# VectorE's pairs of output-weight low halves and the y operations beside them change places in the common step

## The chip, the cores and the metric

The kernel runs on the 8 cores of one Trainium2 chip. The metric is the device time of the slowest core in microseconds (us). Every core does the same work on its own half of one sequence, so the cores don't wait for each other.

## The reference

The input is 4 sequences of 512 tokens with 512 features. The layer is, in order:

- an adaptive layer norm: `h = layernorm(x) * (1 + ca) + sa`, where ca, sa and the gate ga come from a small vector c;
- an SSD (Mamba-2) block: `proj = h @ in_proj_w.T` gives a gate (8192), x (8192), B and C (8 groups x 128 each) and dt (128 heads). x, B and C pass a causal convolution of four taps and SiLU. Per head, `y = y_intra + y_inter + D * x`: y_intra is the decay-weighted product of C, B and x inside a tile, y_inter the product of C with the state carried in;
- `g = y * silu(gate)`, an RMS norm over each group of 1024 channels, and `g @ out_w.T`;
- a residual with gate ga, a second layer norm, a base product with 8 LoRA experts (top 2), and a second residual.

## The kernel before

Each core owns 256 tokens (two tiles of 128) of one sequence and computes the 256 ahead of them as a prefix for the state. The 8 groups of 1024 channels are the steps. For a group g the projection makes ten blocks of 128 channels, (g, 0) for B, (g, 1) for C, (g, 2) to (g, 9) for x. T = 2g and T = 2g + 1 are its two tiles, h = 0 and 1 its halves of 8 heads, q = 0 to 3 its quarters.

Products are made in float16 with a high and a low half of each operand, three matmuls for one (lines 480 to 482). A weight arrives by DMA as float32 in one of five raw slots. ScalarE writes its high half (`split_hi`, line 984), and VectorE its low half (`split_lo`, line 1472). Kind "x" is the weights of a projection block pair, "g" the gate's, "o" the output product's. A piece of kind "x" or "g" is one instruction of 128x1024; a piece of kind "o" is two of 128x512, a pair, with a scale of norm weights per partition. SyncE loads a raw slot again after that.

Every engine has its order written out by hand, one call below another, and waits on semaphores inside each call. The loop `for g in range(4)` is the common step; its body is in each engine's own list, and the steps after it are written out on their own. The calls that matter here:

- VectorE: `tap` (line 1480, three taps of the convolution after ScalarE's first, a block in PSUM and z in SBUF); `prefix_x`, `x_dt`, `x_skip`, `x_weighted` (lines 1487, 1495, 1506, 1515, out of TensorE's transposes of x); `weigh` (1523); `y_inter` (1530): yin from the inter product in PSUM, scaled by a decay; `y_all` (1536): g_sb plus the intra product in PSUM; `tile_state` (1541); `gT_rest` (1545): gT_lo out of the transposes of g; `accumulate` (1556).
- GpSimd: `y_sum` (2254) adds yin into g_sb, and waits for y_all and y_inter of the same (T, h); `gate_product` (2261) multiplies by the gate's SiLU; `s_rest` (2247), `x_rest` (2229), `mask` (2235), `scale_state` (2242), `rms` (2267, 2270).
- TensorE: `project`, `gate`, `out_product` (lines 480 to 482 with wx, wg, wo); `inter` (601), which claims the one bank sbank and so waits until the product before it in that bank was read; `intra` (lines 480 to 482 with s_hi); `prefix_transposes` and `own_transposes` (566); `g_transposes` (620); `scores` (580); `prefix_state` (587). Transposes and scores share two banks in turn, by the list XFILL: `claim_x` waits for the reader of the bank's content two entries before. For prefix_transposes(g+2, 0) that is gT_rest(2g+2, 1), by the words "TG.3.1 TO.2.1 ..." and "TG.2.1 TO.2.0 TP.2.0" of the list.

VectorE's order around the second and third place, before the change:

```
                y_inter(2 * g + 2, 1)
                y_all(2 * g + 2, 1)
                split_lo("o", g + 1, 2)
...
                y_all(2 * g + 3, 0)
                x_dt(g + 2, 0)
                x_skip(g + 2, 0)
                y_inter(2 * g + 3, 0)
                split_lo("o", g + 1, 3)
                tap(g + 2, 6, 1)
                gT_rest(2 * g + 2, 1)
```

Of the kernel before, what the change touches and what calls it, by code (L numbers as in the profile page):

```python
# [98 lines left out]
def build(nc, x_in, w_in, wdt_in, conv_in, small_in, d_in, nw_in, bb_in, c_in, out):  # L99
    with ExitStack() as ctx:  # L100
# [141 lines left out]
        def spread(ap, n, w):  # L242
            return ap.unsqueeze(2).to_broadcast([P, n, w])

        def by(ap, n):
            return ap.rearrange("p (h n) -> p h n", n=n)

        def conv_w(g, j, k):
            o = (g * NA + j) * 5 + k
            return conv_c[:, o:o + 1]  # L250

        def width(j):
            return MT * P + CPAD if j == JC else L

        def blk_no(g, j):
            return g * NA + j
# [7 lines left out]
        def decay_cols(m, lo, n):  # L264
            return cols[:, 3 * m + 1, lo:lo + n]

        def wait_pos(eng, s, n):
            if n > 0:
                eng.wait_ge(s, n)

        def piece_no(p):
            return {"x": NPAIR, "g": 4, "o": 4}[p[0]] * p[1] + (p[2] if p[0] != "g" else 2 * p[2] + p[3])
# [23 lines left out]
        def proj_bank(p):  # L296
            return proj[PPOS[p] % NPB]

        def x_bank(p):
            return xbk[XPOS[p] % NXB]  # L300

        def piece_parts(p):
            r = raw[:, PIDX[p] % NR, :]
            if p[0] == "x":
                s = (p[1] * NPAIR + p[2]) % NXP
                return [(wx_hi[:, s].rearrange("p b k n -> p (b k n)"), wx_lo[:, s].rearrange("p b k n -> p (b k n)"), r, WS)]
            if p[0] == "g":
                u, k = (2 * p[1] + p[2]) % NWG, slice(2 * p[3], 2 * p[3] + 2)
                return [(wg_hi[:, u, k, :].rearrange("p k n -> p (k n)"), wg_lo[:, u, k, :].rearrange("p k n -> p (k n)"), r, WS)]
            res = []  # L310
            for i in range(2):
                k = 2 * p[2] + i
                res.append((wo_hi[:, k, :], wo_lo[:, k, :], r[:, i * D:(i + 1) * D], nw64[:, p[1] * XB + k:p[1] * XB + k + 1]))
            return res
# [1150 lines left out]
        def _(dve):  # L1465
            V = nc.vector

            def split_lo(*p):
                dve.wait_ge(hi_done[p[0]], piece_no(p) + 1)
                parts = piece_parts(p)  # L1470
                for q, (hi, lo, r, scale) in enumerate(parts):
                    ins = V.scalar_tensor_tensor(lo, r, scale, hi, op0=ALU.mult, op1=ALU.subtract)  # L1472
                    if q == len(parts) - 1:
                        ins.then_inc(lo_done[p[0]], 1)

            def tap(g, j, s):
                n, w = blk_no(g, j), width(j)
                dve.wait_ge((t0_done, t1_done, t2_done)[s - 1], n + 1)
                zv = z[:, n % 3, s:w]
                V.scalar_tensor_tensor(zv, proj_bank(("A", g, j))[:, 0:w - s], conv_w(g, j, 3 - s), zv, op0=ALU.mult, op1=ALU.add).then_inc((t1_done, t2_done, t3_done)[s - 1], 1)  # L1480

            def prefix_x(g, q):
                u = 2 * g + q // 2
                dve.wait_ge(tp_done, 4 * g + q + 1)
                dve.wait_ge(cols_done, 3)
                wait_pos(dve, ps_done, u - NXU + 1)
                V.tensor_tensor(by(xpre[:, u % NXU, q % 2].rearrange("p t n -> p (t n)"), HP), by(x_bank(("TP", g, q))[:, :], HP),
                                spread(pw[:, 4 * g + q].rearrange("p t n -> p (t n)"), PT * HQ, HP), ALU.mult).then_inc(xp_done, 1)
# [9 lines left out]
            def x_skip(g, q):  # L1498
                u, n = 2 * g + q // 2, 4 * g + q
                dve.wait_ge(to_done, n + 1)  # L1500
                dve.wait_ge(d_ld, 16)
                if u >= NGU:
                    b, f = divmod(u - NGU, 2)
                    dve.wait_ge(tg_done, 2 * (MT * b + MT - 1) + f + 1)
                    dve.wait_ge(sq_done, 2 * (MT * b + MT - 1) + f + 1)
                V.tensor_tensor(by(g_sb[:, u % NGU, q % 2].rearrange("p m n -> p (m n)"), HP), by(x_bank(("TO", g, q))[:, :], HP),
                                spread(dsk[:, n, :], MT * HQ, HP), ALU.mult).then_inc(xd_done, 1)
# [17 lines left out]
            def y_inter(T, h):  # L1525
                g, m = divmod(T, MT)
                u = 2 * T + h
                dve.wait_ge(in_done, u + 1)
                wait_pos(dve, add_done, u - 1)
                V.tensor_tensor(by(yin[:, h, :], HP), by(sbank[:, :], HP), spread(decay_cols(m, g * HG + h * HH, HH), HH, HP), ALU.mult).then_inc(yi_done, 1)  # L1530

            def y_all(T, h):
                dve.wait_ge(ia_done, 2 * T + h + 1)
                dve.wait_ge(xd_done, 4 * (T // MT) + 2 * h + 2)
                v = g_half(T, h)
                V.scalar_tensor_tensor(v, by(ybank[:, :], CQ), 1.0 / (SS * XS), v, op0=ALU.mult, op1=ALU.add).then_inc(ya_done, 1)  # L1536
# [400 lines left out]
            for g in range(4):  # L1937
                tap(g + 2, 0, 3)
                y_inter(2 * g + 2, 0)
                prefix_x(g + 1, 3)  # L1940
                y_all(2 * g + 2, 0)
                split_lo("o", g + 1, 1)
                x_dt(g + 1, 3)
                tap(g + 2, 1, 1)
                split_lo("x", g + 2, 2)
                tap(g + 2, 1, 2)
                weigh(2 * g + 3, 0)
                tap(g + 2, 1, 3)
                x_skip(g + 1, 3)
                tap(g + 2, 2, 1)  # L1950
                tap(g + 2, 2, 2)
                x_weighted(g + 1, 3)
                weigh(2 * g + 3, 1)
                tap(g + 2, 3, 1)
                tap(g + 2, 2, 3)
                tap(g + 2, 3, 2)
                split_lo("x", g + 2, 3)
                tap(g + 2, 3, 3)
                y_inter(2 * g + 2, 1)
                y_all(2 * g + 2, 1)  # L1960
                split_lo("o", g + 1, 2)
                tap(g + 2, 4, 1)
                tap(g + 2, 4, 2)
                gT_rest(2 * g + 2, 0)
                tap(g + 2, 4, 3)
                tap(g + 2, 5, 1)
                tile_state(g + 1, 1)
                tap(g + 2, 5, 2)
                tap(g + 2, 5, 3)
                y_all(2 * g + 3, 0)  # L1970
                x_dt(g + 2, 0)
                x_skip(g + 2, 0)
                y_inter(2 * g + 3, 0)
                split_lo("o", g + 1, 3)
                tap(g + 2, 6, 1)
                gT_rest(2 * g + 2, 1)
                y_all(2 * g + 3, 1)
                x_weighted(g + 2, 0)
                prefix_x(g + 2, 0)
                split_lo("g", g + 2, 0, 0)  # L1980
                y_inter(2 * g + 3, 1)
                split_lo("x", g + 2, 4)
                split_lo("g", g + 2, 0, 1)
                accumulate(2 * g + 2)
                tap(g + 2, 6, 2)
                prefix_x(g + 2, 1)
                tap(g + 2, 6, 3)
                weigh(2 * g + 4, 0)
                weigh(2 * g + 4, 1)
                split_lo("g", g + 2, 1, 0)  # L1990
                split_lo("x", g + 3, 0)
                gT_rest(2 * g + 3, 0)
                tap(g + 2, 7, 1)
                gT_rest(2 * g + 3, 1)
                tap(g + 2, 7, 2)
                tap(g + 2, 7, 3)
                split_lo("g", g + 2, 1, 1)
                tap(g + 2, 8, 1)
                x_dt(g + 2, 1)
                split_lo("x", g + 3, 1)  # L2000
                tap(g + 2, 8, 2)
                tap(g + 2, 9, 1)
                x_skip(g + 2, 1)
                tap(g + 2, 8, 3)
                x_weighted(g + 2, 1)
                x_dt(g + 2, 2)
                tap(g + 2, 9, 2)
                accumulate(2 * g + 3)
                tap(g + 2, 9, 3)
                x_skip(g + 2, 2)  # L2010
                x_weighted(g + 2, 2)
                prefix_x(g + 2, 2)
                tile_state(g + 2, 0)
                tap(g + 3, 0, 1)
                split_lo("o", g + 2, 0)
                tap(g + 3, 0, 2)
# [496 lines left out]
```

## Time and profile before

| | |
|---|---|
| median of 3 runs | 593.79 us (592.57 to 595.45) |
| profiled execution, its own time | 592.58 us |
| its span on the slowest core (core 0) | 590.8 us (583.9 to 590.8 over the cores) |
| mean granted TensorE clock, core 0 | 0.991 of full speed |
| TensorE matmul busy | 543.3 us, 92% |
| VectorE busy | 546.9 us, 93% |
| ScalarE busy | 456.3 us, 77% |
| GpSimd busy | 332.1 us, 56% |

The span is from the first to the last instruction of one execution; the time lies 1.8 us above it. Busy time is the sum of an engine's instructions. In an order of time, an instruction's start is set against the next one's start on the same engine, since the recorded durations overlap by some 0.08 us on VectorE and by more on TensorE. A bracket at a row's end is the idle time before it and the instruction that ended it. "PE" is TensorE, "DVE" VectorE, "ACT" ScalarE, "POOL" GpSimd.

The loop's four steps run from about 145.5 to 401.1 us, 63.9 us each.

### The profile page before, as it was taken

How to read it: one execution, taken by the hardware profiler on the slowest of the kernel's cores; microseconds unless marked ns; L12 is line 12 of the kernel's file. 1: busy time of each engine (PE TensorE's matmuls, PEld its weight loads, DVE VectorE, ACT ScalarE, POOL GpSimd, SP SyncE). 2: the span in 40 equal slices, each digit the busy share in tenths (PEclk: the TensorE clock that was granted, in tenths of full speed). 3: DMA queues.
4: the chain of work that ended last, by engine and by line, in shares of the span. 5: the costliest groups of instructions: out<-in, count | busy, mean ns of one | idle time of the engine just before them, and what ended most of it. 6: DMA issues, size and time to landing. Idle time of an engine off the chain costs nothing.

```text
span 590.8 us, 9732 instructions; the slowest of 8 cores (583.9 to 590.8 us)
## 1 busy us (share of the span) xinstructions
PE 543.3 (92%) x3217; PEld 288.4 (49%) x3217; DVE 546.9 (93%) x779; ACT 456.3 (77%) x838; POOL 332.1 (56%) x249
## 2 busy tenths in 40 slices
PE   2778999899999999999999999999999998979786
PEld 1434554445555455445555555555545554535343
DVE  6778989899999989998999999999999999999774
ACT  1577997989879787979698887978697996658531
POOL 2236697855475636554656547563654585435831
PEclk9978999999999999999999999999999999999999
DMA  7845134465334632553334533442543343344400
GB/s 245 212 160 216 38 107 99 167 216 198 108 109 142 214 108 86 188 178 117 112 127 151 188 108 107 144 179 107 214 148 104 125 178 126 108 143 179 142 1 36
DMA packets 24369, 83.18 MB, mean 141 GB/s; under 512 B 3072, under 2 KB 3584, under 8 KB 24320
## 3 DMA queue, kind: packets, MB, share of 16 engines
q1 hardware_dynamic: 24032, 82.56, 42.0%
q8 instruction: 26, 0.43, 0.3%
q14 instruction: 23, 0.19, 0.1%
q10 hardware_dynamic: 288, 0.00, 0.0%
HBM read 81.90 MB, written 0.66 MB: 140 GB/s over the span
## 4 chain that ended last, share of the span: by engine, by line
DVE 41%; PE 20%; issue 13%; ACT 11%; POOL 7%; DMA 6%; SPq 1%; DVEq 0%; ACTq 0%; POOLq 0%
DVE z L1480 11%; DVE wo_lo L1472 6%; DMA raw<-in_w 5%; PE bank L480 5%; PE bank L481 5%; PE bank L482 5%; ACT dec L1049 4%; DVE wg_lo L1472 4%; DVE dec L1523 4%; DVE wx_lo L1472 2%; DVE gT_lo L1545 2%; DVE yin L1530 2%; DVE g_sb L1536 2%; POOL raw L2280 2%; POOL s_lo L2247 1%
## 5 line engine op out<-in xcount | busy, mean ns | idle before, releaser
L1480 DVE SCALAR_TENSOR_TENSOR z<-bank,conv_c,z 128x511 f32<-128x511 f32 (+3 forms) x240 | 168.8, 715 | 6.1 <-ACT z L993 4.2
L480 PE MATMUL bank<-hT_hi,wx_hi 128*128 128x512 f16 (+1 forms) x320 | 119.5, 373 | 5.6 <-DVE z L1480 3.5
L481 PE MATMUL bank<-hT_lo,wx_hi 128*128 128x512 f16 (+1 forms) x320 | 119.2, 372 | 0.0
L482 PE MATMUL bank<-hT_hi,wx_lo 128*128 128x512 f16 (+1 forms) x320 | 119.0, 372 | 0.0
L2254 POOL TENSOR_TENSOR g_sb<-g_sb,yin 128x512 f32<-128x512 f32 x32 | 54.5, 1703 | 93.0 <-DVE g_sb L1536 54.5
L993 ACT ACTIVATE z<-bank,conv_c 128x512 f32<-128x512 f32 x80 | 60.2, 753 | 46.5 <-PE bank L482 46.5
L2247 POOL TENSOR_TENSOR s_lo<-dec,s_hi 128x1024 f16<-128x1024 f32 x32 | 74.3, 2323 | 24.0 <-ACT s_hi L1057 23.8
L1049 ACT ACTIVATE dec<-dec,cols 128x128 f32<-128x128 f32 x256 | 76.6, 387 | 0.2
L2229 POOL TENSOR_TENSOR x_lo<-xdt,x_hi 128x512 f16<-128x512 f32 x32 | 41.2, 1288 | 52.6 <-ACT x_hi L1031 52.6
L1472 DVE SCALAR_TENSOR_TENSOR wo_lo<-raw,nw,wo_hi 128x512 f16<-128x512 f32 x56 | 61.0, 1129 | 0.0
L1472 DVE SCALAR_TENSOR_TENSOR wx_lo<-raw,wx_hi 128x1024 f16<-128x1024 f32 x40 | 51.1, 1278 | 3.7 <-ACT wx_hi L984 3.7
L480 PE MATMUL bank<-wg_hi,hT_hi 128*128 128x512 f16 x128 | 49.5, 387 | 3.6 <-DVE z L1480 3.6
L480 PE MATMUL bank<-wo_hi,gT_hi 128*128 128x512 f16 x128 | 48.5, 379 | 3.9 <-DVE gT_lo L1545 3.8
L984 ACT ACTIVATE wx_hi<-raw 128x1024 f16<-128x1024 f32 x40 | 41.9, 1049 | 11.9 <-DMA raw<-in_w 11.9
L480 PEld LDWEIGHTS bank<-hT_hi,wx_hi 128*128 128x128 f16 x320 | 31.7, 99 | 37.1 <-DVE z L1480 5.2
L481 PE MATMUL bank<-wg_lo,hT_hi 128*128 128x512 f16 x128 | 49.5, 387 | 0.0
L482 PE MATMUL bank<-wg_hi,hT_lo 128*128 128x512 f16 x128 | 49.5, 387 | 0.0
L482 PEld LDWEIGHTS bank<-hT_hi,wx_lo 128*128 128x128 f16 x320 | 31.6, 99 | 35.4 <-issue 1.9
L481 PE MATMUL bank<-wo_lo,gT_hi 128*128 128x512 f16 x128 | 48.5, 379 | 0.0
L482 PE MATMUL bank<-wo_hi,gT_lo 128*128 128x512 f16 x128 | 48.5, 379 | 0.0
L2261 POOL TENSOR_TENSOR g_sb<-g_sb,sg 128x512 f32<-128x512 f32 x32 | 47.7, 1494 | 0.8
L1015 ACT ACTIVATE xc<-z 128x512 f32<-128x512 f32 x64 | 39.4, 623 | 9.2 <-DVE z L1480 9.1
(187 smaller groups left out, 1237.4 us busy)
## 6 DMA issues: line engine op xcount, KB each, us to landing
raw<-in_w SPq DMA_DIRECT2D x119, 512.0 KB, 4.3
dec<-cum_dram SPq DMA_DIRECT2D x32, 512.0 KB, 4.6
xpre<-in_x SPq DMA_DIRECT2D x4, 256.0 KB, 4.4
raw<-in_x SPq DMA_DIRECT2D x2, 256.0 KB, 3.9
out<-xc SPq DMA_DIRECT2D x2, 256.0 KB, 2.1
S<-in_wdt SPq DMA_DIRECT2D x1, 256.0 KB, 11.5
raw<-in_w SPq DMA_DIRECT2D x1, 256.0 KB, 2.9
raw<-in_bb SPq DMA_DIRECT2D x1, 256.0 KB, 3.5
```

The lines of the kernel that those rows point to most:

```text
L480: mm(out_ap, ah, bh, start=(k == 0), stop=False)
L481: mm(out_ap, ah, bl, start=False, stop=False)
L482: last = mm(out_ap, al, bh, start=False, stop=(k == n_k - 1))
L984: ins = A(hi, r, ACT.Copy, scale=scale)
L993: A(z[:, n % 3, 0:w], proj_bank(("A", g, j))[:, 0:w], ACT.Identity, bias=conv_w(g, j, 4), scale=conv_w(g, j, 3)).then_inc(t0_done, 1)
L1049: r = A(v, v, ACT.Exp, bias=cols[:, 3 * (T % MT), c:c + 1], scale=-1.0)
L1472: ins = V.scalar_tensor_tensor(lo, r, scale, hi, op0=ALU.mult, op1=ALU.subtract)
L1480: V.scalar_tensor_tensor(zv, proj_bank(("A", g, j))[:, 0:w - s], conv_w(g, j, 3 - s), zv, op0=ALU.mult, op1=ALU.add).then_inc((t1_done, t2 ...
L2229: G.tensor_tensor(x_lo[:, g % 2, q, :], xdt[:, n % NXD, :], x_hi[:, g % 2, q, :], ALU.subtract).then_inc(xlo_done, 1)
L2247: G.tensor_tensor(s_lo[:, h, :], dec[:, u % ND, :], s_hi[:, h, :], ALU.subtract).then_inc(slo_done, 1)
L2254: G.tensor_tensor(v, v, by(yin[:, h, :], CQ), ALU.add).then_inc(add_done, 1)
L2261: G.tensor_tensor(v, v, by(sg[:, h, T % NSG, :], CQ), ALU.mult).then_inc(gm_done, 1)
```

## The change

In the body of VectorE's common step, which runs four times, `split_lo("o", g + 1, q)` for q = 1, 2, 3 moves up: for q = 1 ahead of y_all(2g+2, 0), for q = 2 ahead of y_inter(2g+2, 1) and y_all(2g+2, 1), for q = 3 ahead of y_inter(2g+3, 0). The other engines' lists, and VectorE's lists before and after the loop, stay as they are.

```diff
--- before.py
+++ after.py
@@ -1938,8 +1938,8 @@
                 tap(g + 2, 0, 3)
                 y_inter(2 * g + 2, 0)
                 prefix_x(g + 1, 3)
+                split_lo("o", g + 1, 1)
                 y_all(2 * g + 2, 0)
-                split_lo("o", g + 1, 1)
                 x_dt(g + 1, 3)
                 tap(g + 2, 1, 1)
                 split_lo("x", g + 2, 2)
@@ -1956,9 +1956,9 @@
                 tap(g + 2, 3, 2)
                 split_lo("x", g + 2, 3)
                 tap(g + 2, 3, 3)
+                split_lo("o", g + 1, 2)
                 y_inter(2 * g + 2, 1)
                 y_all(2 * g + 2, 1)
-                split_lo("o", g + 1, 2)
                 tap(g + 2, 4, 1)
                 tap(g + 2, 4, 2)
                 gT_rest(2 * g + 2, 0)
@@ -1970,8 +1970,8 @@
                 y_all(2 * g + 3, 0)
                 x_dt(g + 2, 0)
                 x_skip(g + 2, 0)
+                split_lo("o", g + 1, 3)
                 y_inter(2 * g + 3, 0)
-                split_lo("o", g + 1, 3)
                 tap(g + 2, 6, 1)
                 gT_rest(2 * g + 2, 1)
                 y_all(2 * g + 3, 1)
```

## Rows read from the trace of the kernel before

**Rows 1.** Table of stretches, first and last common step; engines' busy us (instructions), clock, DMA.
```profile
145.50:209.40 63.90, 63.25 (x393) 33.72 (x390) 62.68 (x85) 54.14 (x99) 36.32 (x26) 1.00 0.42 141
...
337.20:401.10 63.90, 63.25 (x393) 33.71 (x390) 62.09 (x84) 54.63 (x101) 36.31 (x26) 1.00 0.38 132
```

**Rows 2.** TensorE's waits from 140 to 400 us: total, times, longest (us).
```profile
PE bank L566 <- DVE gT_lo L1545: 2.3, 4, 0.6
```

**Rows 3.** Order of time, TensorE, 235.5 to 243 us: start, us, engine, line, operation.
```profile
235.64 0.60 PE L566 MATMUL bank<-ident,xc 128*128 128x128 f32 x4
236.08 1.02 PE L601 MATMUL bank<-S,CT 128*128 128x512 f32 x2
236.94 0.38 PE L480 MATMUL bank<-wg_hi,hT_hi 128*128 128x512 f16 x1
...
240.23 1.10 PE L601 MATMUL bank<-S,CT 128*128 128x512 f32 x2
241.91 0.63 PE L566 MATMUL bank<-ident,xc 128*128 128x128 f32 x4 [0.58 <-DVE gT_lo L1545]
```

**Rows 4.** Order of time, VectorE, 185 to 250 us.
```profile
206.93 1.40 DVE L1472 SCALAR_TENSOR_TENSOR wo_lo<-raw,nw,wo_hi 128x512 f16<-128x512 f32 x2
208.25 1.52 DVE L1480 SCALAR_TENSOR_TENSOR z<-bank,conv_c,z 128x510 f32<-128x510 f32 x2
...
214.97 0.49 DVE L1480 SCALAR_TENSOR_TENSOR z<-bank,conv_c,z 128x259 f32<-128x259 f32 x1 [0.47 <-ACT z L993]
216.41 1.23 DVE L1472 SCALAR_TENSOR_TENSOR wx_lo<-raw,wx_hi 128x1024 f16<-128x1024 f32 x1 [0.95 <-ACT wx_hi L984]
...
219.07 0.48 DVE L1480 SCALAR_TENSOR_TENSOR z<-bank,conv_c,z 128x257 f32<-128x257 f32 x1
219.47 0.68 DVE L1506 TENSOR_TENSOR g_sb<-bank,dsk 128x512 f32<-128x512 f32 x1
...
227.92 2.42 DVE L1472 SCALAR_TENSOR_TENSOR wo_lo<-raw,nw,wo_hi 128x512 f16<-128x512 f32 x2
230.27 1.52 DVE L1480 SCALAR_TENSOR_TENSOR z<-bank,conv_c,z 128x511 f32<-128x511 f32 x2
...
236.28 0.69 DVE L1495 TENSOR_TENSOR xdt<-bank,dtx 128x512 f32<-128x512 f32 x1
236.88 0.68 DVE L1506 TENSOR_TENSOR g_sb<-bank,dsk 128x512 f32<-128x512 f32 x1
237.48 0.68 DVE L1530 TENSOR_TENSOR yin<-bank,cols 128x512 f32<-128x512 f32 x1
238.08 2.42 DVE L1472 SCALAR_TENSOR_TENSOR wo_lo<-raw,nw,wo_hi 128x512 f16<-128x512 f32 x2
240.43 0.74 DVE L1480 SCALAR_TENSOR_TENSOR z<-bank,conv_c,z 128x511 f32<-128x511 f32 x1
241.09 0.68 DVE L1545 SCALAR_TENSOR_TENSOR gT_lo<-bank,gT_hi 128x512 f16<-128x512 f32 x1
```

**Rows 5.** Order of time, GpSimd, 200 to 275 us.
```profile
218.61 1.28 POOL L2261 TENSOR_TENSOR g_sb<-g_sb,sg 128x512 f32<-128x512 f32 x1
...
228.09 1.71 POOL L2254 TENSOR_TENSOR g_sb<-g_sb,yin 128x512 f32<-128x512 f32 x1 [4.04 <-DVE g_sb L1536]
229.75 1.54 POOL L2235 TENSOR_SCALAR_AFFINE_SELECT dec<-dec 128x1024 f32<-128x1024 f32 x1
...
232.51 2.13 POOL L2247 TENSOR_TENSOR s_lo<-dec,s_hi 128x1024 f16<-128x1024 f32 x1
234.60 1.09 POOL L2235 TENSOR_SCALAR_AFFINE_SELECT dec<-dec 128x1024 f32<-128x1024 f32 x1
238.31 1.64 POOL L2254 TENSOR_TENSOR g_sb<-g_sb,yin 128x512 f32<-128x512 f32 x1 [2.63 <-DVE yin L1530]
```

**Rows 6.** Order of time, ScalarE, 200 to 275 us.
```profile
232.54 1.32 ACT L984 ACTIVATE wo_hi<-raw,nw 128x512 f16<-128x512 f32 x2
...
254.47 0.60 ACT L1074 ACTIVATE gT_hi<-bank 128x512 f16<-128x512 f32 x1 [0.31 <-PE bank L620]
```

## The prediction

> **What bounds the kernel now.** I read the table of stretches first, because the share of the whole span mixes start, steps and end. In the four common steps, 63.90 us each (the rows are the first and the last), TensorE is busy for 63.25 us [rows 1]: there the time is TensorE's, VectorE's 62.1 to 62.7 us come close, and ScalarE and GpSimd have room. So a change on VectorE is worth only what TensorE now loses by waiting for VectorE.
>
> Next I read TensorE's waits over these steps. One line holds all of them: the transposes of line 566 wait four times for VectorE's gT_lo, 2.3 us in total [rows 2]; the other cores answer the same. TensorE's order of time shows what one costs. An inter product normally takes 0.86 us to the next start (236.08 to 236.94); inter(2g+3, 1) starts at 240.23, and prefix_transposes(g+2, 0) only at 241.91, not at 240.23 + 0.86 = 241.09 [rows 3]. That is 0.82 us lost in each step (0.58 us of it is what the row books as idle, since ends are modelled): 4 x 0.82 = 3.3 us. The transposes claim the bank of g_transposes(2g+2, 1), which is free once gT_rest(2g+2, 1) has read it.
>
> Then VectorE, back from that gT_rest. It starts at 241.09 and ends at 241.77, 0.14 us ahead of the transposes. Ahead of it VectorE is busy without a gap: x_dt 236.28, x_skip 236.88, y_inter 237.48, the pair 238.08, a tap 240.43 [rows 4]. The x_dt at 236.28 itself can't come sooner: TensorE's own_transposes(g+2, 0) run at 235.64, the next product starts at 236.08 [rows 3], and the last transpose has to end.
>
> In this stretch one entry is too long. The pair at 238.08 keeps VectorE for 240.43 - 238.08 = 2.35 us, as does the one at 227.92 (to 230.27), while the pair of the same shape at 206.93 takes 208.25 - 206.93 = 1.32 us [rows 4]. All twelve pairs of the change (three in each step) are of the slow kind, with 2.42 or 2.43 us for two. What differs is GpSimd: its addition g_sb + yin starts right behind the y operation, at 228.09 and 238.31, just inside the pair, and takes 1.71 and 1.64 us [rows 5]; at 206.93 GpSimd has nothing to do. So the addition waits for the pair's first half to end (0.66 us by half of 1.32), runs, and holds back the second half: 1.03 us lost on VectorE for each pair.
>
> **The change, part by part.** No instruction is added or removed; per step three pairs go ahead of one or two y operations, so 12 pairs in four steps. No DMA is issued on VectorE; the pairs free their raw slots 0.6 to 1.2 us plus up to 1.03 us earlier, so SyncE's loads can only start sooner. Each pair needs its high half from ScalarE: the latest is place three's, done at 232.54 + 1.32 = 233.86, 3.6 us ahead of its new start [rows 6]. No new wait there.
>
> Now the y operation is late instead, by one pair. As the addition starts only behind it, the pair runs with GpSimd idle, at 1.32 us, so the y operation is 1.32 us late, and all behind both is 1.03 us early.
>
> How the addition gets on beside what follows (taps, x_dt, all with one operand from PSUM) is the cost the trace must bound. If it blocked these as it blocks the pair, the 1.03 us would come back and the gain be 0. But GpSimd's product at 218.61 (1.28 us) lies beside the tap at 219.07, and that takes the 0.48 us of its kind, followed 0.40 us later by x_skip at its usual 0.68 [rows 4, 5]. I take no cost. The Trainium skill (SBUF — State Buffer, the section on its two separate sides) says that VectorE with two SBUF inputs and GpSimd exclude each other for a whole instruction; by it the sum stays at the full 1.03 us per pair, since a tap has one input from PSUM; these rows agree.
>
> Place one (y_all and the pair before x_dt): the 1.03 us is lost at once, because VectorE already idles 0.47 us for ScalarE's tap at 214.97 and 0.95 us for wx_hi at 216.41 [rows 4]. Worth 0.
>
> Place two: behind it VectorE would be 1.03 us early, and waits again at the latest at x_dt, whose transposes TensorE runs at 235.64. Worth 0, with a small reserve ahead of x_dt. On GpSimd the addition starts at 228.09 + 1.32 = 229.4 and takes 1.2 us without its wait (now it waits for the pair's first half, to 227.92 + 0.66 = 228.58, and ends at 229.80). It ends at 230.6, 0.8 us late. The mask behind it took 1.54 us at 229.75, beside the pair's second half, and 1.09 us at 234.60 [rows 5], so it gives 0.45 us back: the rest of GpSimd's queue (the product, s_rest at 232.51, the mask at 234.60) is about 0.35 us late. s_rest ends at 235.0, and its reader, intra(2g+3, 1), runs just ahead of 240.23 [rows 3].
>
> Place three decides: x_dt 236.28, x_skip 236.88, the pair at 237.48, y_inter at 237.48 + 1.32 = 238.80 to 239.48, tap 239.40, gT_rest 240.06 to 240.74. With the 0.14 us to TensorE that is 240.88, ahead of 241.09 by 0.2 us: the stall of 0.82 us goes. y_inter is 1.32 us late, and inter(2g+3, 1), which needs its bank, starts at 240.23, 0.75 us after y_inter's new end; had the pair stayed at 2.35 us, that product would be 0.4 us late. GpSimd is free: its mask at 234.60 then ends at about 236.05, ahead of 237.48. What is late next is TensorE itself.
>
> **The sum.** Per step TensorE gains 0.82 us, and all queues follow it, because VectorE is ahead by 1.03 us: ScalarE has 9 us of room in each step's sum [rows 1], though a chain of its own runs until it waits 0.31 us for TensorE's transposes at 254.47 [rows 6]. Bounds: 0 and 4 x 1.03 = 4.1 us. I take 4 x 0.82 = 3.3 us, plus 0.2 us for smaller stalls behind, of which the 0.2 us that VectorE leads by may take something: 3.5 us. The steps that follow the loop are not changed and start that much earlier. The profiled execution took 592.58 us for a span of 590.8 us, and would come to 589.1 us; it lay 1.2 us under the median of 593.79 us, from which I forecast 593.8 - 3.5 = 590.3 us, 0.6% less. About 0.5% (3.0 us) is what a measurement of this kernel can tell from no change, so even a right mechanism may read as no change.
>
> **Rivals.**
> - *ScalarE takes over.* It runs without a break from x_head (which follows x_dt at 236.28) to 254.47, where its only slack is 0.31 us [rows 6]. If TensorE needs gT_hi of that chain at once, only 0.31 us per step stays: 4 x 0.31 = 1.2 us, 592.6 us. Against: TensorE has whole products behind these transposes before it needs that result. Chance 0.15.
> - *It doesn't do what it says.* The slow pair belongs to something other than GpSimd, or the addition blocks the tap instead: the 1.03 us stays on VectorE. 593.8 us. For: the split's slow half isn't seen alone. Against: the tap at 219.07. Chance 0.13.
> - *More is freed.* The pair's whole 1.03 us reaches TensorE, place two's reserve covers x_dt, and small stalls vanish: 4.1 us, 589.7 us. Chance 0.12.
> - *Slower.* GpSimd's queue slips behind place two until s_rest (2.13 us, 232.51) stands in front of the pair of place three. The pair then takes 2.13 + 1.32 = 3.45 us; y_inter ends at 237.48 + 3.45 + 0.68 = 241.61, and gT_rest at 237.48 + 3.45 + 0.60 + 0.66 + 0.68 = 242.87, with 0.14 at TensorE 243.0 against 241.91 now: 1.1 us per step, 4.4 us, 598.2 us. It decides once s_rest ends after 237.5, 2.8 us later than now; my count gives 0.35 us. The Trainium skill's same section says that whichever of the two starts first blocks the other fully, GpSimd as well; by it this rival is a real order of events, if a late one. Chance 0.05.
>
> **How the numbers follow.** The forecast has 0.55. Its own range is 2.7 to 4.1 us with 0.2% of measurement on either side, 588.5 to 592.3 us. The stated range adds the two smaller rivals, 588.5 to 594.4 us, and leaves out the slower one and stray readings. Faster by over 0.5%: three quarters of the forecast's 0.55, most of 0.12, little of 0.15: 0.55. Slower by over 0.5%: 0.05. Within: 0.40.
>
> **What would show it.** Right: the 12 pairs at 1.3 us to the next start, in place of 2.35; GpSimd's addition at some 1.2 us; no entry of L566 behind gT_lo in the four steps; 63.1 us from step to step; VectorE idle for longer at the tap (214.97) and new idle time ahead of x_dt. Wrong: a pair still at 2.35 us, a tap longer than 0.74 us beside the addition, inter (line 601) waiting for yin, or the line-566 wait replaced by one for ScalarE's gT_hi.

## The result, and the profile after

The changed kernel took 590.03 us against 592.61 us in the runs beside it (medians of 11 each); the ratio is 0.9955, with a 95% interval of 0.9939 to 0.9971. A second comparison, with other runs of both, gave 0.9975 (0.9952 to 0.9997). Some executions fall into a slower state, with a lower granted clock on one or both of the chip's dies (cores 0 to 3 and 4 to 7); the ratios and intervals leave them out. So it is faster, by 0.25 to 0.45%, at the edge of what a measurement of this kernel can tell. The trace tells more, because the steps repeat to 0.01 us while the cores' start varies: the first accumulate of VectorE's list that adds (line 1556) starts between 177.8 and 184.4 us in both kernels, depending on core and run.

The profiled execution took 593.72 us for a span of 591.9 us, on core 2. That is longer than the median, and the last section shows where this core lost 3.4 us behind the loop. In the four steps it agrees with the other seven.

The table of stretches of the changed kernel, core 2, first and last common step:

```profile
145.30:208.40 63.10, 63.06 (x389) 33.79 (x387) 59.91 (x85) 54.27 (x100) 33.38 (x26) 1.00 0.45 142
334.60:397.70 63.10, 63.06 (x391) 33.79 (x387) 59.29 (x84) 54.56 (x101) 33.38 (x26) 1.00 0.39 134
```

A step is 63.1 us in place of 63.9 [rows 1], and TensorE is busy for all but 0.04 us of it. VectorE's busy time fell from 62.1 to 59.3 us in the last step, GpSimd's from 36.3 to 33.4: no instruction was saved, both had been waiting inside their instructions. From one accumulate(2g+2) to the next a step is 63.11 us on each of the eight cores, before 63.90. From accumulate(1), the last ahead of the loop, to accumulate(9), the last of the loop, it is 246.7 us on every core where it was 249.9: 3.2 us, four times 0.79. That would be a ratio of 0.9946. The first comparison's interval holds that, the second's doesn't, so the whole kernel may have gained less there than its four steps; why is not shown.

TensorE's waits from 140 to 400 us, where the kernel before had four for 2.3 us [rows 2], are gone; the view has its two heading lines and nothing below:

```profile
core 2 of [0, 1, 2, 3, 4, 5, 6, 7], span 591.9 us
engine line waited for: us in total, times, longest us
```

TensorE's order of time around the transposes of line 566:

```profile
234.45 0.60 PE L566 MATMUL bank<-ident,xc 128*128 128x128 f32 x4
234.89 1.02 PE L601 MATMUL bank<-S,CT 128*128 128x512 f32 x2
...
239.04 1.10 PE L601 MATMUL bank<-S,CT 128*128 128x512 f32 x2
239.98 0.60 PE L566 MATMUL bank<-ident,xc 128*128 128x128 f32 x4
```

inter(2g+3, 1) starts 4.15 us behind inter(2g+3, 0), as before [rows 3], and the transposes 0.94 us behind it, where that took 1.68 us.

VectorE's order of time in one step. The pairs are at 209.70, 225.56 and 236.30:

```profile
209.70 1.41 DVE L1472 SCALAR_TENSOR_TENSOR wo_lo<-raw,nw,wo_hi 128x512 f16<-128x512 f32 x2
...
213.81 0.49 DVE L1480 SCALAR_TENSOR_TENSOR z<-bank,conv_c,z 128x259 f32<-128x259 f32 x1 [1.50 <-ACT z L993]
215.24 1.23 DVE L1472 SCALAR_TENSOR_TENSOR wx_lo<-raw,wx_hi 128x1024 f16<-128x1024 f32 x1 [0.94 <-ACT wx_hi L984]
...
225.56 1.41 DVE L1472 SCALAR_TENSOR_TENSOR wo_lo<-raw,nw,wo_hi 128x512 f16<-128x512 f32 x2
226.89 0.68 DVE L1530 TENSOR_TENSOR yin<-bank,cols 128x512 f32<-128x512 f32 x1
...
228.38 1.53 DVE L1480 SCALAR_TENSOR_TENSOR z<-bank,conv_c,z 128x511 f32<-128x511 f32 x2 [0.21 <-ACT z L993]
...
235.09 0.69 DVE L1495 TENSOR_TENSOR xdt<-bank,dtx 128x512 f32<-128x512 f32 x1 [0.64 <-PE bank L566]
...
236.30 1.41 DVE L1472 SCALAR_TENSOR_TENSOR wo_lo<-raw,nw,wo_hi 128x512 f16<-128x512 f32 x2
237.62 0.69 DVE L1530 TENSOR_TENSOR yin<-bank,cols 128x512 f32<-128x512 f32 x1
238.22 0.74 DVE L1480 SCALAR_TENSOR_TENSOR z<-bank,conv_c,z 128x511 f32<-128x511 f32 x1
238.88 0.68 DVE L1545 SCALAR_TENSOR_TENSOR gT_lo<-bank,gT_hi 128x512 f16<-128x512 f32 x1
```

All three pairs take 1.32 or 1.33 us to the next start (the one at 209.70 is followed by y_all at 211.03), in place of 2.35 [rows 4]. Place one's gain turns into waiting: 1.50 us at the tap in place of 0.47. Place two's goes to 0.21 us at the tap and to 0.64 us ahead of x_dt. From x_dt on the order is as forecast: gT_rest starts 3.79 us behind x_dt, where it was 4.81. (At the tap after y_all, 228.38, GpSimd is adding; the two taps take 1.45 us to the next start, as any two.)

GpSimd's order of time, with its addition at 228.25 and 238.45:

```profile
228.25 1.27 POOL L2254 TENSOR_TENSOR g_sb<-g_sb,yin 128x512 f32<-128x512 f32 x1 [5.39 <-DVE g_sb L1536]
...
231.77 2.15 POOL L2247 TENSOR_TENSOR s_lo<-dec,s_hi 128x1024 f16<-128x1024 f32 x1
233.86 1.10 POOL L2235 TENSOR_SCALAR_AFFINE_SELECT dec<-dec 128x1024 f32<-128x1024 f32 x1
238.45 1.28 POOL L2254 TENSOR_TENSOR g_sb<-g_sb,yin 128x512 f32<-128x512 f32 x1 [3.49 <-DVE yin L1530]
```

The addition takes 1.27 us where it took 1.71 and 1.64 [rows 5], now that it waits for nobody.

### The profile page after: what moved, and what is told of

The parts are those of the page before. It is cut to its first block, busy times and chain, and to the rows that moved or that the text cites. A ratio compares the mean times of both kernels' runs of the same rounds, so it can differ in the third digit from the quotient of the medians.

```text
span 591.9 us, 9732 instructions; the slowest of 8 cores (581.5 to 591.9 us)
## 1 busy us (share of the span) xinstructions
PE 546.4 (92%) x3217; PEld 290.3 (49%) x3217; DVE 537.2 (91%) x779; ACT 456.5 (77%) x838; POOL 320.6 (54%) x249
## 4 chain that ended last, share of the span: by engine, by line
PE 54%; DVE 26%; issue 8%; ACT 4%; POOL 4%; DMA 3%; SPq 0%; DVEq 0%; ACTq 0%; POOLq 0%
PE bank L480 14%; PE bank L481 13%; PE bank L482 13%; DVE z L1480 7%; DMA raw<-in_w 3%; DVE wo_lo L1472 3%; PE bank L566 3%; PE bank L587 3%; PE bank L601 3%; DVE dec L1523 2%; PE bank L620 2%; DVE wx_lo L1472 2%; PE bank L594 1%; DVE g_sb L1536 1%; DVE gT_lo L1545 1%
## 5 line engine op out<-in xcount | busy, mean ns | idle before, releaser
L2254 POOL TENSOR_TENSOR g_sb<-g_sb,yin 128x512 f32<-128x512 f32 x32 | 50.5, 1580 | 104.1 <-DVE g_sb L1536 66.9
L2247 POOL TENSOR_TENSOR s_lo<-dec,s_hi 128x1024 f16<-128x1024 f32 x32 | 70.2, 2192 | 25.1 <-ACT s_hi L1057 25.1
L480 PE MATMUL bank<-wo_hi,gT_hi 128*128 128x512 f16 x128 | 49.7, 389 | 3.6 <-DVE gT_lo L1545 3.5
L482 PE MATMUL bank<-wo_hi,gT_lo 128*128 128x512 f16 x128 | 49.7, 388 | 0.0
L1472 DVE SCALAR_TENSOR_TENSOR wo_lo<-raw,nw,wo_hi 128x512 f16<-128x512 f32 x56 | 48.6, 909 | 0.0
```

The lines of the kernel that those rows point to most:

```text
L480: mm(out_ap, ah, bh, start=(k == 0), stop=False)
L482: last = mm(out_ap, al, bh, start=False, stop=(k == n_k - 1))
L2247: G.tensor_tensor(s_lo[:, h, :], dec[:, u % ND, :], s_hi[:, h, :], ALU.subtract).then_inc(slo_done, 1)
L2254: G.tensor_tensor(v, v, by(yin[:, h, :], CQ), ALU.add).then_inc(add_done, 1)
```

## The experiments

Each kernel was timed in five rounds beside the kernel before. The step is read from accumulate(2g+2) to the next, a median over the cores; where no spread is given, all eight agree to 0.01 us.

| kernel | ratio, 95% interval | step, us |
|---|---|---|
| before | 1 | 63.90 |
| changed | 0.9955 (0.9939 to 0.9971), again 0.9975 (0.9952 to 0.9997) | 63.11 |
| third place alone | 0.9947 (0.9921 to 0.9973) | 63.11 |
| first two places alone | 1.0023 (0.9984 to 1.0061) | 63.90 |
| before, addition waits | 0.9960 (0.9931 to 0.9989) | 63.11 |
| y_inter last | 0.9989 (0.9960 to 1.0017) | 63.71 |
| mask at the pair | 0.9988 (0.9968 to 1.0008) | 63.72 |
| s_rest at the pair | none: 610.15 us, one run | 68.1 (66.6 to 68.4, means over a core's steps) |
| written-out steps too | 0.9905 (0.9888 to 0.9923) | 63.11 |
| second addition too | 0.9942 (0.9924 to 0.9960) | 62.88 |
| all | 0.9897 (0.9874 to 0.9921) | 62.88 |

**The third place alone.**

```diff
                 x_skip(g + 2, 0)
+                split_lo("o", g + 1, 3)
                 y_inter(2 * g + 3, 0)
-                split_lo("o", g + 1, 3)
```

> Only the third place is changed (the pair q = 3 ahead of y_inter(2g+3, 0)). My theory, place three alone gives the gain: a step of 63.1 us in place of 63.9, no wait of line 566 for gT_lo in the four steps, ratio to the kernel before 0.9945 to 0.9965. Without place two VectorE has no reserve ahead of x_dt, so up to 0.2 us of the stall may stay in each step (63.3 us). Rival, places one and two carry part of it: at least 0.3 us of the stall stays in each step, ratio 0.998.

The step is the changed kernel's 63.11 us. Not even the 0.2 us that I had allowed for the missing reserve shows: VectorE reaches x_dt without idle time, and still in time.

**The first two places alone.** The kernel before with `split_lo("o", g + 1, 1)` and `split_lo("o", g + 1, 2)` moved as in the change, and the third left.

> Only the first and second place are changed. My theory: both pairs take 1.32 us, VectorE waits 0.6 us or more ahead of x_dt, the stall of 0.82 us at line 566 stays in all four steps, 63.9 us per step, ratio 0.999 to 1.001. Rival, VectorE's sum counts: 2.06 us less on VectorE per step brings 0.5 us or more per step, ratio 0.996 or less.

The wait of line 566 stays as it was, in TensorE's waits from 140 to 400 us:

```profile
PE bank L566 <- DVE gT_lo L1545: 2.3, 4, 0.6
```

VectorE's order of time in this kernel shows the two pairs' gain waited away ahead of x_dt, and the third pair slow as ever (240.28 - 237.93 = 2.35 us):

```profile
236.13 0.69 DVE L1495 TENSOR_TENSOR xdt<-bank,dtx 128x512 f32<-128x512 f32 x1 [0.64 <-PE bank L566]
...
237.93 2.42 DVE L1472 SCALAR_TENSOR_TENSOR wo_lo<-raw,nw,wo_hi 128x512 f16<-128x512 f32 x2
240.28 0.74 DVE L1480 SCALAR_TENSOR_TENSOR z<-bank,conv_c,z 128x511 f32<-128x511 f32 x1
```

So 2.06 us less on VectorE in a step are worth nothing at places one and two, and 1.03 us at place three are worth the whole gain.

**The order of before, with the addition made to wait.** In GpSimd's list:

```diff
+                if g < 4:
+                    wait_split(pool, ("o", g + 1, 3))
                 y_sum(2 * g + 3, 0)
```

> VectorE's order is that of the kernel before; GpSimd's addition y_sum(2g+3, 0) waits in the four steps until the pair q = 3 is done. Nothing else changes. Theory, the addition in between is what makes the pair slow: the pair at place three takes 1.32 us though y_inter still runs ahead of it, the other two pairs keep 2.35 us, the stall goes, 63.1 us per step and a ratio of 0.9945 to 0.9965 as with the third place alone. Rival, the pair is slow for where it stands behind a y operation that reads PSUM: it keeps 2.35 us and the time is that of before.

This is the kernel that settles the cause, because VectorE's list is that of before. VectorE's order of time, with the pairs of place two (223.34) and place three (233.50):

```profile
223.34 2.42 DVE L1472 SCALAR_TENSOR_TENSOR wo_lo<-raw,nw,wo_hi 128x512 f16<-128x512 f32 x2
...
232.90 0.68 DVE L1530 TENSOR_TENSOR yin<-bank,cols 128x512 f32<-128x512 f32 x1
233.50 1.41 DVE L1472 SCALAR_TENSOR_TENSOR wo_lo<-raw,nw,wo_hi 128x512 f16<-128x512 f32 x2
234.82 0.74 DVE L1480 SCALAR_TENSOR_TENSOR z<-bank,conv_c,z 128x511 f32<-128x511 f32 x1
235.48 0.68 DVE L1545 SCALAR_TENSOR_TENSOR gT_lo<-bank,gT_hi 128x512 f16<-128x512 f32 x1
```

and GpSimd's addition behind the latter:

```profile
234.98 1.28 POOL L2254 TENSOR_TENSOR g_sb<-g_sb,yin 128x512 f32<-128x512 f32 x1 [3.88 <-DVE wo_lo L1472]
```

Place three's pair takes 1.32 us though y_inter runs ahead of it, place two's is still the slow kind with its 2.42 us, and the step is 63.11 us. It isn't where the pair stands that costs, nor the y operation, but GpSimd's addition in between its halves.

**y_inter(2g+3, 0) last.** The changed kernel, with twice the delay:

```diff
-                y_inter(2 * g + 3, 0)
                 tap(g + 2, 6, 1)
                 gT_rest(2 * g + 2, 1)
+                y_inter(2 * g + 3, 0)
```

> The changed kernel with y_inter(2g+3, 0) two operations later still, behind the tap and gT_rest. This doubles the delay that the change brings to the y operation. Theory: y_inter ends 1.26 us later than in the changed kernel, past the point (0.75 us) from which inter(2g+3, 1) must wait; line 601 then waits for yin by some 0.4 to 0.6 us as idle time, TensorE starts the transposes 1.0 to 1.3 us later than it could, 63.9 to 64.4 us per step, ratio 1.000 to 1.003. Rival, that there is slack enough at inter: the time of the changed kernel, 0.9955.

TensorE's order of time, core 7: inter(2g+3, 1) now waits for yin.

```profile
240.55 1.12 PE L601 MATMUL bank<-S,CT 128*128 128x512 f32 x2 [0.41 <-DVE yin L1530]
241.51 0.60 PE L566 MATMUL bank<-ident,xc 128*128 128x128 f32 x4
```

The wait is there, 0.41 us of idle time as expected. The step is 0.60 us longer than the changed kernel's, not 0.8 to 1.3: I had counted the whole 1.26 us as lost, though the slack comes off first: in the changed kernel y_inter ends at 237.62 + 0.69 = 238.31 and inter starts at 239.04, 0.73 us later, and 1.26 - 0.73 = 0.53. The y operation's lateness is free up to that point and paid beyond it (0.60 us measured by 0.53 counted).

**GpSimd's mask at the pair.** The changed kernel; GpSimd's mask, which has one input, is held until x_skip is done, just ahead of the pair.

```diff
+                if g < 4:
+                    pool.wait_ge(xd_done, 4 * (g + 2) + 1)
                 mask(2 * g + 4, 1)
                 y_sum(2 * g + 3, 0)
```

> The changed kernel; in the four steps GpSimd's mask(2g+4, 1) waits for x_skip(g+2, 0), so that it becomes ready just as the pair of place three starts. The mask has one input, the addition has two. Theory, any GpSimd operation on SBUF excludes the pair: the mask runs between the two halves, the pair takes 0.66 + 1.1 + 0.66 = 2.4 us to the next start, gT_rest is 1.1 us late, the wait of line 566 for gT_lo is back (0.5 to 0.8 us), 63.9 to 64.1 us per step, ratio 0.999 to 1.003. Rival, an operation with one input leaves the pair alone: 1.32 us for the pair, 63.1 us per step.

VectorE's and GpSimd's order of time:

```profile
235.17 2.23 DVE L1472 SCALAR_TENSOR_TENSOR wo_lo<-raw,nw,wo_hi 128x512 f16<-128x512 f32 x2
237.33 0.68 DVE L1530 TENSOR_TENSOR yin<-bank,cols 128x512 f32<-128x512 f32 x1
```

```profile
235.40 1.46 POOL L2235 TENSOR_SCALAR_AFFINE_SELECT dec<-dec 128x1024 f32<-128x1024 f32 x1 [2.64 <-DVE g_sb L1506]
```

The pair takes 237.33 - 235.17 = 2.16 us, not 1.32: an operation with one input holds it back too. It costs 0.84 us rather than the 1.1 that I expected, and the step 0.61 us. The wait of line 566 for gT_lo is back, with 0.9 us booked for the four steps.

**s_rest at the pair.** The same wait one call earlier, ahead of s_rest(2g+3, 1). This is the slower rival's order of events.

> The same with s_rest(2g+3, 1), 2.13 us long, ahead of the mask: the order of events of the prediction's slower rival, made on purpose. Theory: the pair takes 0.66 + 2.1 + 0.66 = 3.4 us to the next start, gT_rest is done 2.1 us later than in the changed kernel, TensorE starts its transposes 1.9 us later: 65.0 us per step, 1.1 us more than before, 4 x 1.1 = 4.4 us, ratio 1.005 to 1.010. Rival, the pair's second half gets in ahead of s_rest: 1.4 us for the pair, and only s_rest's own lateness shows at TensorE's intra, some 0.5 us per step over the changed kernel.

The pair was held back as expected, but the price was four times as high: 4.5 us per step on core 2 over the kernel before, not 1.1. One run stands for this kernel; its 610.15 us is 17.6 us above 592.56, the run of the kernel before next to it, and 4 x 4.5 = 18. VectorE's and GpSimd's order of time, core 2:

```profile
240.44 3.28 DVE L1472 SCALAR_TENSOR_TENSOR wo_lo<-raw,nw,wo_hi 128x512 f16<-128x512 f32 x2
243.64 0.68 DVE L1530 TENSOR_TENSOR yin<-bank,cols 128x512 f32<-128x512 f32 x1
...
258.07 3.15 DVE L1472 SCALAR_TENSOR_TENSOR wx_lo<-raw,wx_hi 128x1024 f16<-128x1024 f32 x1
261.13 0.68 DVE L1545 SCALAR_TENSOR_TENSOR gT_lo<-bank,gT_hi 128x512 f16<-128x512 f32 x1
```

```profile
240.60 2.57 POOL L2247 TENSOR_TENSOR s_lo<-dec,s_hi 128x1024 f16<-128x1024 f32 x1 [4.75 <-DVE g_sb L1506]
...
257.59 2.54 POOL L2247 TENSOR_TENSOR s_lo<-dec,s_hi 128x1024 f16<-128x1024 f32 x1 [1.91 <-ACT s_hi L1057]
```

The pair takes 243.64 - 240.44 = 3.20 us. TensorE's order of time, core 2:

```profile
238.60 0.60 PE L566 MATMUL bank<-ident,xc 128*128 128x128 f32 x4
...
243.23 0.20 PE L480 MATMUL bank<-x_hi,s_hi 128*128 128x64 f16 x1 [0.58 <-POOL s_lo L2247]
...
244.38 1.12 PE L601 MATMUL bank<-S,CT 128*128 128x512 f32 x2 [0.28 <-DVE yin L1530]
245.72 0.63 PE L566 MATMUL bank<-ident,xc 128*128 128x128 f32 x4 [0.22 <-DVE gT_lo L1545]
```

The own transposes to the prefix transposes take 245.72 - 238.60 = 7.12 us, 6.27 before [rows 3]: 0.85 us. That is near the 1.1 of the prediction, but it did not come by gT_lo alone, as the prediction had it. TensorE waits first for s_rest's own s_lo at intra(2g+3, 1) (the delayed s_rest ends at 240.60 + 2.57 = 243.17), then for yin, and for gT_lo only 0.22 us are left. So the rival's event at intra came along with the slow pair, and this kernel does not price the pair by itself.

The split at 258.07 then runs into the next s_rest as well, since both have moved, and takes 3.06 us to the next start in place of 1.1. It holds gT_rest(2g+3, 0), for which TensorE waits at the next transposes (1.94 us more than before). And behind that wait TensorE's clock is lower for a while, which costs another 1.69 us, shown in the last section. 0.85 + 1.94 + 1.69 = 4.48. The steps of this trace bear the parts out one by one: core 5's first step, where s_rest started 0.9 us behind the split and didn't hold it, is 64.75 us (63.90 + 0.85); four steps in which the split was held and the clock stayed are 66.69 us (another 1.94); the others are 68.36 to 68.38 us.

**Further along the same line.** Three kernels apply what was found where the change doesn't: the same moves in the two written-out steps behind the loop, six pairs (with pair (6, 2) the split x (7, 2) moves too); in the loop, the other addition of the step,

```diff
-                y_inter(2 * g + 3, 1)
                 split_lo("x", g + 2, 4)
                 split_lo("g", g + 2, 0, 1)
+                y_inter(2 * g + 3, 1)
```

and both together, with y_inter(11, 1) as well.

> The changed kernel, with the same moves in the two written-out steps behind the loop: pairs (5, 1), (5, 2), (5, 3), (6, 1), (6, 2), (6, 3), and with (6, 2) the split x (7, 2), go ahead of the y operations beside them. Theory: in the step of group 6 TensorE's stall of 1.5 us ahead of line 566 shrinks by 1.0 us; the next step has stalls with other ends (weigh, gT_lo, transposes of x), of which some 0 to 1 us goes. Together 1.0 to 2.0 us below the changed kernel, ratio to the kernel before 0.992 to 0.994. Rival, the gain is given back at the end, where TensorE waits for other work: same time as the changed kernel.

> The changed kernel, with y_inter(2g+3, 1) also moved, behind the splits x (g+2, 4) and g (g+2, 0, 1) in the four steps. Theory: the addition y_sum(2g+3, 1) no longer falls among the splits, VectorE gains 1.1 us there, but TensorE has only 0.2 us of stall left in a step (behind gT_lo at own_transposes(g+2, 1)): at most 4 x 0.2 = 0.8 us, ratio 0.994 to 0.9955. Rival, VectorE is the bound by now (its waits are elsewhere): 0.5 us or more per step, ratio 0.992.

> The moves of the two runs before it together, with the later y_inter(11, 1) as well. The sum of both: 1.0 to 2.8 us below the changed kernel, ratio 0.991 to 0.994.

> The changed kernel itself, beside these on the same chip. Ratio 0.9939 to 0.9971, as measured before.

The written-out steps give more than I expected, a ratio of 0.9905 in place of 0.992 to 0.994: from accumulate(2), the first that adds, to accumulate(13) it is 320.0 us on the middle core, 323.1 in the changed kernel, so 3.0 us where I had expected 1.0 to 2.0. (The stretch behind accumulate(13) takes a core 77.4 to 79.6 us in the kernel before and 77.4 to 79.1 in the changed one, so the gain is read ahead of it.) The second addition gives 0.23 us per step, the last of TensorE's stall there, and no more. Together they are 3.5 us below the changed kernel on the same stretch (319.6 us), and at 0.9897, faster than the kernel before by 1.0% and, with an interval that ends at 0.9921, than the changed kernel.

## Why it went as it did, step by step

**What bounds.** TensorE in the steps, and VectorE only by way of one wait: as read. The two counter-proofs are the first two places alone (VectorE 2 us lighter, nothing gained) and the third alone (everything gained).

**The slow pair.** Read from two pairs with GpSimd's addition inside and one without; shown by the kernel that only makes the addition wait.

**Place one and place two at 0.** Right, with the waits where they were forecast (the tap, wx_hi, x_dt).

**Place three at 0.82 us.** Right in mechanism, slightly too large: 0.79 us per step. I had taken 0.86 us as the time of any inter product to the next start. The one behind intra takes 0.94 us in the trace after (239.04 to 239.98), and its row already was the longer one before, 1.10 us beside 1.02 [rows 3]. So 1.68 - 0.94 = 0.74 us of the 0.82 was stall. The remaining 0.05 us I didn't place.

**The 0.2 us for smaller stalls.** This step of the sum failed. The prediction added 0.2 us over the four steps and named no stall for it, and nothing came. One small stall there is, at own_transposes(g+2, 1), about 0.2 us in each step, and it stayed: prefix_state ahead of it to these transposes takes 1.94 us before, 1.93 us after (252.31 to 254.24), and 1.72 us with the second addition moved. That kernel shows why: it is held by the next group of splits, with its own addition inside, which the change doesn't touch. The sum is then 4 x 0.79 = 3.2 us, not 3.5. The timed runs gave 2.6 us between medians, and 1.7 to 3.6 us by the interval; the forecast of 3.5 us lies at its upper end, and 590.3 us beside the 590.03 measured is closer than the mechanism deserves, since the kernel before came out 1.2 us lower in its new runs. That closeness is luck. The second comparison's interval ends at 2.8 us. The prediction gave 0.55 to a gain of over 0.5% and 0.40 to a smaller difference; both measurements are the latter.

**The late y operation, ScalarE, GpSimd's queue.** At no cost, as forecast. y_inter's slack of 0.75 us was measured at 0.73. GpSimd's s_rest ended 1.17 us ahead of x_dt's start in place of 1.64, and its mask 0.13 us in place of 0.59, so both are some 0.5 us later, where the count was 0.35.

**The rivals.** ScalarE taking over didn't happen: no wait of TensorE in the four steps is left. That it doesn't do what it says is ruled out by the pairs at 1.32 us and the tap of 0.74 us beside the addition. More was not freed: 0.79 us per step came, not 1.03. The slower rival's order of events was made on purpose, and costs four times my price: I had followed only its first stall, and only by way of gT_rest, where s_rest's own lateness at intra came first.

## What to carry to other kernels

Look at the mean of a group that should have one duration: the longest half of a pair took 1.77 us where 0.74 is its own, and the difference was another engine's operation, released by the instruction just ahead. In this kernel, an operation on VectorE that releases GpSimd is best followed by operations with one operand in PSUM, and the ones with both in SBUF go ahead of it. Then ask which one of them stands in front of a wait of the engine that bounds: here one pair in three did, and only that one paid.

## What the runs showed of the hardware

**How long GpSimd holds VectorE back.** Three operations of GpSimd fell between a pair's halves. The addition, 1.27 us alone, cost the pair 1.03 us; the mask, 1.09 us alone, 0.84 us; s_rest, 2.13 us alone, 3.20 - 1.32 = 1.88 us. Each time it is the operation's own duration less 0.25 us. The Trainium skill (SBUF — State Buffer, the section on its two separate sides) describes an exclusive lock for the whole instruction; these runs agree, up to the 0.25 us.

**TensorE's clock after a stall.** In the kernel with s_rest at the pair, TensorE waited 1.99 us for gT_lo. Its order of time, and the table of stretches with the granted clock (the column ahead of the DMA share), core 2:

```profile
258.08 1.88 PE L587 MATMUL bank<-xpre,Btok 128*128 128x512 f32 x4
261.96 0.63 PE L566 MATMUL bank<-ident,xc 128*128 128x128 f32 x4 [1.99 <-DVE gT_lo L1545]
...
263.99 0.63 PE L481 MATMUL bank<-hT_lo,wx_hi 128*128 128x512 f16 x1
...
266.48 0.38 PE L482 MATMUL bank<-hT_hi,wx_lo 128*128 128x512 f16 x1
```

```profile
255.00:258.00 3.00, 3.00 (x19) 1.62 (x17) 3.00 (x3) 2.51 (x4) 1.09 (x2) 1.00 0.22 85
...
264.00:266.00 2.00, 2.00 (x6) 0.74 (x5) 2.00 (x3) 0.00 (x0) 0.00 (x0) 0.51 0.98 285
...
268.00:272.00 4.00, 4.00 (x21) 1.92 (x20) 2.93 (x6) 3.35 (x7) 3.13 (x2) 1.00 0.76 247
```

Behind the wait a matmul of 512 columns starts every 0.43 us in place of 0.21, at a granted clock of 0.51, the lower level of 1.2 GHz, until about 266 us; that projection of twelve matmuls takes 4.28 us and not 2.59. The stall was paid nearly twice. It did not follow every such wait: of 31 waits of 2.0 us at this place, over eight cores and four steps, 27 were followed by the slower matmuls and four were not, and those four are the steps of 66.69 us. The profiled execution of the changed kernel has the same on its slowest core, in a written-out step: a wait of 2.02 us there, and

```profile
434.00:438.00 4.00, 4.00 (x15) 1.75 (x15) 3.66 (x5) 3.99 (x14) 0.77 (x1) 0.64 0.72 245
438.00:442.00 4.00, 4.00 (x23) 2.26 (x22) 3.43 (x4) 3.97 (x8) 4.00 (x3) 1.00 0.75 242
```

On core 0 of the same execution the wait at this place was 1.25 us, and the clock stayed at 1.00; on the other six cores it was 1.24 to 1.26 us, with matmuls 0.21 us apart behind it. None of the waits of 0.6 us in the kernel before took it down.

**Which of the two engines comes first.** Core 2 waited longer there after the same kind of hold, at a place that the change doesn't touch. VectorE's order of time, core 2:

```profile
409.02 2.73 DVE L1588 SCALAR_TENSOR_TENSOR raw<-raw,silu_c 128x512 f32<-128x512 f32 x1
```

This instruction takes 0.75 us on the other seven cores. GpSimd's s_rest starts 0.06 to 0.08 us behind it there, by the rows, and lasts 2.67 to 2.69 us; on core 2 it starts 0.05 us behind it and lasts its own 2.13 us, and VectorE is the one held, by 1.98 us. From there to the gT_rest that TensorE waits for, VectorE has no idle time, so it stays that late. The same happened on one core each of the kernels with the written-out steps and with the mask at the pair, and on none of the kernel before. From accumulate(2) to accumulate(13) these three cores took 3.4, 1.4 and 2.0 us longer than the middle core of their execution. Two starts a few hundredths of a microsecond apart decide it, so it can hit a core in one execution and not in the next.
